# A graph kernel of four layers: layer 0 and attention in one block, with attention's first steps inside the last chunk's tail, and the key parts copied on chip

## What was changed

The key parts no longer go to memory and back: 16 copies per chunk (4 stacked parts of 4 heads, 32 partitions by 2 KB each) take them from the split tiles straight into `k_stack`. ScalarE issues them in each chunk; in the last chunk SyncE issues the 8 copies of the low part. The key is projected and split ahead of the query, each with semaphores of its own, and value and skip are projected into PSUM of their own instead of into that of query and key. The memory for `k_parts` is gone.

Layer 0 and attention share one block, one set of PSUM tiles (`m.pairs`) and semaphores that stay; SBUF tiles of the two overlap and are guarded by waits. The last chunk's steps are handed to attention as functions, and stand between attention's first steps on each engine. In the code below, `behind` in ScalarE's part is the function of the code before; `NCH` is 8, `NS`, `HEADS` and `PARTS` are 4. Renamed semaphores, the order in which SBUF tiles are declared, and the places where `sem` and tiles are entered are left out.

```diff
--- before.py
+++ after.py
@@ -187,24 +186,26 @@
...
-        acc = [bank(f"acc{k}", 2) for k in range(2)]
-        node = bank("node")
-        proj = bank("proj", 2)
...
+        acc = m.pairs[0:2]
+        node, vs_acc = m.pairs[2][:, 0:CW], m.pairs[2]
+        proj = m.pairs[3]
...
-        block = ctx.enter_context(nc.Block())
+        block = m.block
...
@@ -226,7 +227,14 @@
             weights += [(m.b_ih[:, gate:gate + 1], one_col(t["L2_gnn_b_ih"][rows])),
                         (m.b_hh[:, gate:gate + 1], one_col(t["L2_gnn_b_hh"][rows]))]
         W_ALL = 16 * len(weights)
-        K_STEPS = 8 + NORM_STEPS + 4
+        K_STEPS = 8 + NORM_STEPS + 3
+        K_ALL = 16 * 4 * HEADS
+
+        def stack_k(engine, e, s):
+
+            for h in range(HEADS):
+                engine.dma_start(m.k_stack[s * HC:(s + 1) * HC, h, bass.ts(e, CW)].bitcast(F32),
+                                 (high, low)[s // 2][h * HC:(h + 1) * HC, 1, :].bitcast(F32)).then_inc(k_loaded, 16)
 
         def each(engine, body):
 
@@ -235,7 +243,6 @@
             with engine.Fori(1, NCH // 2) as j:
                 for k in range(2):
                     body(j * 2 + k, k, j * 2 + (k - 1), False)
-            body(None, 0, NCH - 1, False)
 
         @block.sync
         def _(sp):
...
@@ -282,6 +289,8 @@
 
             def turn_h(e):
                 pe.wait_ge(h_ready, e + 1)
+                if not (isinstance(e, int) and e == 0):
+                    pe.wait_ge(vs_out, e)
                 for b in range(CB):
                     last = pe.transpose(node[:, b * P:(b + 1) * P], h_c[:, b, :], m.ident[:])
                 last.then_inc(h_turned, 1)
@@ -291,14 +300,13 @@
                 if isinstance(e, int) and e == 0:
                     pe.wait_ge(weights_out, 1)
                 else:
-                    pe.wait_ge(vs_out, e)
-                pe.matmul(proj[:, 0:CW], w_q[:], h_t[:], start=True, stop=True).then_inc(qk_ready, 1)
-                pe.matmul(proj[:, CW:2 * CW], w_k[:], h_t[:], start=True, stop=True).then_inc(qk_ready, 1)
+                    pe.wait_ge(q_split, e)
+                pe.matmul(proj[:, CW:2 * CW], w_k[:], h_t[:], start=True, stop=True).then_inc(k_ready, 1)
+                pe.matmul(proj[:, 0:CW], w_q[:], h_t[:], start=True, stop=True).then_inc(q_ready, 1)
 
             def project_vs(e):
-                pe.wait_ge(qk_split, 2 * e + 2)
                 for b in range(CB):
-                    last = pe.matmul(proj[:, b * 2 * D:(b + 1) * 2 * D], h_t[:, b * P:(b + 1) * P], w_vs[:],
+                    last = pe.matmul(vs_acc[:, b * 2 * D:(b + 1) * 2 * D], h_t[:, b * P:(b + 1) * P], w_vs[:],
                                      start=True, stop=True)
                 last.then_inc(vs_ready, 1)
 
...
@@ -316,9 +324,17 @@
                 if opening:
                     turn_weights()
 
+            def last_turn():
+                turn_h(NCH - 1)
+
+            def last_projections():
+                project_qk(NCH - 1)
+                project_vs(NCH - 1)
+
             pe.wait_ge(ones_ready, 1)
             pe.wait_ge(ident_ready, 1)
             each(pe, body)
+            m.last.turn, m.last.project = last_turn, last_projections
 
         @block.scalar
...
@@ -347,22 +363,33 @@
                     act.wait_ge(h_turned, e + 1)
                     act.activation(h_t[:], node[:], ACT.Copy).then_inc(ht_ready, 1)
                 elif g == 6:
-                    for k, parts in enumerate((dram.q_parts, dram.k_parts)):
-                        act.wait_ge(qk_split, 2 * e + k + 1)
-                        for s, half in enumerate((high, low)):
-                            to = parts[:, s * HC:(s + 1) * HC, bass.ts(e, CW)]
-                            act.dma_start(to, half[:, k, :].bitcast(F32)).then_inc(qk_stored, 16)
+                    act.wait_ge(k_split, 2 * e + 2)
+                    for s in range(4):
+                        stack_k(act, e, s)
+                    store_q(e)
                 elif g == 7:
                     act.wait_ge(vs_out, e + 1)
                     act.dma_start(at(nodes(dram.skip), e), skip[:]).then_inc(skip_stored, 16)
 
-            def fetch_k(e):
-
-                act.wait_ge(qk_stored, 64 * e + 64)
-                for s in range(4):
-                    of = dram.k_parts[:, s // 2 * HC:(s // 2 + 1) * HC, bass.ts(e, CW)]
-                    act.dma_start(m.k_stack[s * HC:(s + 1) * HC, :, bass.ts(e, CW)].bitcast(F32),
-                                  of.rearrange("h s n -> s h n")).then_inc(k_loaded, 16)
+            def store_q(e):
+                act.wait_ge(q_split, e + 1)
+                for s, half in enumerate((high, low)):
+                    act.dma_start(dram.q_parts[:, s * HC:(s + 1) * HC, bass.ts(e, CW)], half[:, 0, :].bitcast(F32)).then_inc(q_stored, 16)
+
+            def last_norm():
+                behind(1, NCH - 1)
+
+            def last_h_t():
+                behind(3, NCH - 1)
+
+            def last_parts():
+                act.wait_ge(k_split, 2 * NCH - 1)
+                for s in range(2):
+                    stack_k(act, NCH - 1, s)
+                store_q(NCH - 1)
+
+            def last_skip():
+                behind(7, NCH - 1)
 
             first.squares(act, 0)
             first.root(act, 0)
...
@@ -379,16 +406,12 @@
                         first.root(act, g + 1)
                     if e is not None:
                         behind(g, e)
-                        if g == 4 and not (isinstance(e, int) and e == 0):
-                            fetch_k(e - 1)
                 if opening:
                     act.wait_ge(weights_turned, 1)
                     act.activation(m.w_gru[:], proj[:, 0:7 * P].rearrange("p (k o) -> p k o", k=7), ACT.Copy).then_inc(weights_out, 1)
 
             each(act, body)
-            fetch_k(NCH - 1)
-            for stored, n in ((x1_stored, 16), (skip_stored, 16), (k_loaded, 64)):
-                act.wait_ge(stored, n * NCH)
+            m.last.norm, m.last.h_t, m.last.parts, m.last.skip = last_norm, last_h_t, last_parts, last_skip
 
         @block.vector
...
@@ -426,21 +449,23 @@
 
             def split_qk(e, step, later):
                 if later:
-                    dve.wait_ge(qk_stored, 64 * e)
-                for k in range(2):
-                    dve.wait_ge(qk_ready, 2 * e + k + 1)
-                    if k == 0:
-                        step(dve.tensor_scalar(full[:, 0, :], proj[:, 0:CW], b_q[:], float(HC) ** -0.5, ALU.add, ALU.mult))
-                    else:
-                        step(dve.tensor_scalar(full[:, 1, :], proj[:, CW:2 * CW], b_k[:], None, ALU.add))
-                    step(dve.tensor_copy(high[:, k, :], full[:, k, :]))
-                    dve.tensor_tensor(low[:, k, :], full[:, k, :], high[:, k, :].bitcast(F32), ALU.subtract).then_inc(qk_split, 1)
+                    dve.wait_ge(k_loaded, K_ALL * e)
+                    dve.wait_ge(q_stored, 32 * e)
+                dve.wait_ge(k_ready, e + 1)
+                step(dve.tensor_scalar(full[:, 1, :], proj[:, CW:2 * CW], b_k[:], None, ALU.add))
+                dve.tensor_copy(high[:, 1, :], full[:, 1, :]).then_inc(k_split, 1)
+                dve.wait_ge(k_split, 2 * e + 1)
+                dve.tensor_tensor(low[:, 1, :], full[:, 1, :], high[:, 1, :].bitcast(F32), ALU.subtract).then_inc(k_split, 1)
+                dve.wait_ge(q_ready, e + 1)
+                step(dve.tensor_scalar(full[:, 0, :], proj[:, 0:CW], b_q[:], float(HC) ** -0.5, ALU.add, ALU.mult))
+                step(dve.tensor_copy(high[:, 0, :], full[:, 0, :]))
+                dve.tensor_tensor(low[:, 0, :], full[:, 0, :], high[:, 0, :].bitcast(F32), ALU.subtract).then_inc(q_split, 1)
 
             def add_vs(e, later):
                 dve.wait_ge(vs_ready, e + 1)
                 if later:
                     dve.wait_ge(skip_stored, 16 * e)
-                vs = proj[:].rearrange("p (b k d) -> p b k d", b=CB, k=2)
+                vs = vs_acc[:].rearrange("p (b k d) -> p b k d", b=CB, k=2)
                 bias = lambda k: b_vs[:, k * D:(k + 1) * D].unsqueeze(1).to_broadcast([P, CB, D])
                 dve.tensor_tensor(m.v[:, bass.ts(e, CB), :], vs[:, :, 0, :], bias(0), ALU.add)
...
+            def last_split():
+                split_qk(NCH - 1, last_step, True)
+
+            def last_vs():
+                add_vs(NCH - 1, True)
+
             each(dve, body)
-
-            step = Chain(dve, row_steps)
-            total, some, safe = (row_deg[:, k, :] for k in range(3))
-            dve.wait_ge(rows_act, NG // 2 * NCH)
-            dve.wait_ge(rows_dve, NG // 2 * NCH)
-            step(dve.reduce_sum(total, row_part[:].rearrange("p c b -> p b c"), AX_X))
-            step(dve.tensor_scalar(some, total, 0.0, None, ALU.is_gt))
-            step(dve.tensor_tensor(safe, total, some, ALU.mult))
-            step(dve.tensor_scalar(some, some, -1.0, 1.0, ALU.mult, ALU.add))
-            step(dve.tensor_tensor(safe, safe, some, ALU.add))
```

(133 more changed lines are left out.)

7 lines of the change are left out of this document (4 added, 3 removed).

## What the kernel has to compute

```python
h = jnp.maximum(_layernorm(x, axis=-1), 0.0)
x = x + _L0_gnn_ref(h, adj)          # (adj.T @ h) / column sums
h = jnp.maximum(_layernorm(x, axis=-1), 0.0)
x = x + _L1_gnn_ref(h, adj, ...)     # attention, 4 heads of 32, masked where adj == 0
...
def _L0_gnn_ref(X, H):
    msg = jnp.matmul(H.T, X)
    inv_deg = 1.0 / H.sum(axis=0)
    inv_deg = jnp.where(jnp.isinf(inv_deg), 0.0, inv_deg)
    return msg * inv_deg[:, None]
...
    q = (x @ Wq + bq).reshape(n, H, C)
    k = (x @ Wk + bk).reshape(n, H, C)
    v = (x @ Wv + bv).reshape(n, H, C)
    attn = jnp.einsum('nhc,mhc->hnm', q, k) / np.float32(np.sqrt(C))
    mask = adj == 0.0
...
    out = jnp.einsum('hnm,mhc->hnc', alpha, v)
    x_r = x @ Ws + bs
    beta = jax.nn.sigmoid(jnp.concatenate([out, x_r, out - x_r], axis=-1) @ Wb)
    return beta * x_r + (1.0 - beta) * out
```

## Baseline

| what | value |
|---|---|
| time, median of 3 (lowest, highest) | 2149.45 us (2149.21, 2150.45) |
| the profiled execution: time, span | 2151.55 us, 2149.8 us |
| PE busy in the span | 1989.3 us, 93% |
| DVE busy | 1716.3 us, 80% |
| ACT busy | 1541.5 us, 72% |
| POOL busy | 572.9 us, 27% |
| mean granted clock of PE | 0.981 |

### Its profile

How to read it: one execution, slowest core, us unless ns; L and a number is a source line. 1 busy time by engine, 2 the same in 40 slices (tenths; PEclk the granted TensorE clock), 3 DMA queues, 4 the chain that set the end, 5 groups by cost and what they waited for, 6 DMA issues and landing times. The chain is left out here.

```text
span 2149.8 us, 54387 instructions
## 1 busy us (share of the span) xinstructions
PE 1989.3 (93%) x19383; PEld 1692.0 (79%) x19383; DVE 1716.3 (80%) x2623; ACT 1541.5 (72%) x2097; POOL 572.9 (27%) x310
## 2 busy tenths in 40 slices
PE   7988874999999999999999999994898898999998
PEld 7977863888888888888888888883665667887887
DVE  6554454889888988988889888976877878888887
ACT  6333322888888888888888888885767776777776
POOL 1000002444454544545444454403101110000000
PEclk9999996999999999999999999997999999999999
DMA  9998966454454555455454454516678778999997
GB/s 308 287 286 278 278 214 176 133 145 132 133 144 135 136 140 135 135 142 136 133 146 131 134 144 134 138 44 215 222 251 263 241 255 295 363 365 369 368 367 256
DMA packets 357636, 446.50 MB, mean 208 GB/s; under 512 B 19664, under 2 KB 201936, under 8 KB 357584
## 3 DMA queue, kind: packets, MB, share of 16 engines
q1 hardware_dynamic: 336768, 423.69, 63.1%
q10 hardware_dynamic: 20816, 22.16, 3.9%
HBM read 361.89 MB, written 83.89 MB: 207 GB/s over the span
## 5 line engine op out<-in xcount | busy, mean ns | idle before, releaser
L822 DVE CUSTOM_DVE_ANT_0 at_probs<-at_scores,at_mask 128x1024 f32<-128x1024 f32 x512 | 618.8, 1219 | 66.2 <-PE at_scores L681 56.5
L636 POOL TENSOR_SCALAR at_mask<-at_a_in 128x1024 bf16<-128x1024 f32 x124 | 449.9, 3628 | 720.2 <-DMA at_a_in<-adj_in 473.6
L1183 DVE TENSOR_TENSOR ll_a_low<-ll_a_in,ll_a_high 128x1024 fp32r<-128x1024 f32 x384 | 472.0, 1266 | 93.9 <-ACT ll_a_high L1118 80.0
L696 PE MATMUL at_turned<-ident,at_probs 128*128 128x128 f32 x4096 | 518.8, 275 | 3.1 <-ACT at_probs L768 2.8
L696 PEld LDWEIGHTS at_turned<-ident,at_probs 128*128 128x128 f32 x4096 | 460.3, 141 | 65.1 <-issue 28.6
L768 ACT ACTIVATE at_probs<-at_probs,at_neg 128x2048 f32<-128x2048 f32 x256 | 509.3, 1995 | 0.0
L773 ACT ACTIVATE at_probs<-at_turned 128x1024 f32<-128x1024 f32 x384 | 394.3, 1027 | 140.6 <-PE at_turned L696 140.2
L1118 ACT ACTIVATE ll_a_high<-ll_a_in 128x1024 fp32r<-128x1024 f32 x384 | 395.9, 1055 | 91.6 <-PE ll_acc L1050 91.6
L681 PE MATMUL at_scores<-k_stack_sb,at_q_in 128*128 128x512 f32 x1024 | 363.8, 437 | 2.6 <-DVE at_top L822 2.6
L1048 PE MATMUL ll_acc<-ll_a_high,ll_h_high 128*128 128x512 f32 x768 | 317.3, 413 | 37.4 <-DVE ll_a_low L1183 23.0
L1049 PE MATMUL ll_acc<-ll_a_low,ll_h_high 128*128 128x512 f32 x768 | 303.1, 395 | 0.0
(11 more groups left out here) (172 smaller groups left out, 1482.2 us busy)
## 6 DMA issues: line engine op xcount, KB each, us to landing
ll_a_in<-adj_t SPq DMA_DIRECT2D x256, 512.0 KB, 5.0
l_a_in<-adj_in SPq DMA_DIRECT2D x64, 1024.0 KB, 12.6
at_a_in<-adj_in SPq DMA_DIRECT2D x128, 512.0 KB, 5.3
adj_t<-at_stage SPq DMA_DIRECT2D x128, 512.0 KB, 3.8
ll_a_in<-adj_in SPq DMA_DIRECT2D x128, 512.0 KB, 6.9
k_stack_sb<-k_parts ACTq DMA_DIRECT2D x32, 256.0 KB, 7.4
at_q_in<-q_parts SPq DMA_DIRECT2D x256, 32.0 KB, 3.8
l_x<-x_in SPq DMA_DIRECT2D x8, 256.0 KB, 9.1
```

What stands on the lines that cost most here:

```text
L636: pool.tensor_scalar(mask[:, k, c * SW:(c + 1) * SW], a_in[:, c * SW:(c + 1) * SW], 0.0, HIDE, ALU.is_equal, ALU.mult).then_inc(mask_ready, 1)
L696: last = pe.transpose(turned[p % 2][:, r * P:(r + 1) * P], probs[:, h, p * WIDE + r * P:p * WIDE + (r + 1) * P], m.ident[:])
L822: dve.tensor_tensor_reduce(out=probs[:, h, part], in0=scores[p % 2][:], in1=mask[:, k, part], scale=1.0, scalar=HIDE / 2, op0=ALU.add, op1 ...
L1183: dve.tensor_tensor(a_low[:, g % SPLITS], a_in[:, g % RING], a_high[:, g % SPLITS].bitcast(F32), ALU.subtract)\
```

## Forecast, written ahead of the run

The prediction took a chain of dependent steps and a barrier, with no engine full, as the bound. It summed 20.7 us at the passage and 5 us in layer 0 to 25.7 us, forecasting 2123 us, range 2111 to 2132.

## On the chip

New time over old: 0.9853, so faster.

| | before | after |
|---|---|---|
| time, median (lowest to highest) | 2149.69 us (2149.21 to 2150.45, 4 runs) | 2119.39 us (2113.88 to 2120.05, 4 runs) |
| ratio to before | | 0.9853, 95% interval 0.9836 to 0.987 |
| span of the profiled execution | 2149.8 us | 2117.4 us |
| last matmul of layer 0 ends, near | 309.7 us | 285.4 us |
| first unit turns its probabilities | 368.21 us | 335.80 us |

A forecast was written before the change was run, and what follows sets the result against it.

The forecast's parts named there:

- The bound: Where the change acts, no engine is full; a chain of dependent steps runs, then starts again behind a barrier.
- The term for layer 0: Layer 0: key copies spare 4 of 22.16 MB on ScalarE's queue, 15 us of transfer time, counted as 5 us saved.
- The cut: Layer 0: 15 us counted as 5, for other causes of idle queues at borders and ScalarE's 16 copies (7.1 us).
- Its fear: Layer 0's chunk borders: small copies delay ScalarE's row sums, 7 chunks lose over 4 us each, 2157 us; slower 0.05.
- The term for the passage: From layer 0 to attention: without memory trip and barrier, first unit at 347.5 instead of 368.2 us, 20.7 us saved.
- Three sizes: Passage: 8 copies at 0.45 us, first store about 329; fourth stage copy ends 10 us later, 339; first unit 347.5.
- the steps named: Passage, behind the fourth stage copy: the score (about 1 us), four mask steps of 1.22 us, the exponential of 2 us.

## Review

### Why the prediction was right, and where its terms missed

The forecast was 2123 us with a range of 2111 to 2132 us, a sum of 20.7 us saved at the passage to attention and 5 us in layer 0. The kernel takes 2119.39 us. The number holds; neither term does.

**The main cause.** The change makes the kernel 30.3 us faster (2149.69 to 2119.39 us) mostly inside layer 0, not at the passage to attention: 24.3 us against 8.1 us in the traces. What held layer 0 up was the key's trip through memory on ScalarE's DMA queue, beside the stream of adjacency loads. TensorE waited 29.3 us for that stream before and 8.3 us after. With the key's stores and loads issued by GpSimd on another queue, all bytes unchanged, the seven chunks between the first and the last messages took 247.9 us instead of 264.2 us; with the key loads cut to a quarter of their bytes they took 237.4 us; the changed kernel takes 239.8 us. So 16.3 us can be had without sparing a byte. Of the 8.1 us that are left, 6.0 us stand in the second chunk, where TensorE starved and the granted clock fell to 0.50 for some 4 us.

**By what way the trip held layer 0 up is only in part shown.** ScalarE also sums the rows of every other group of the adjacency, which gives the ring's buffers back. At five of the seven borders one store's issue on its queue took 6.1 to 8.3 us, and the sum behind it came late. But SyncE, which refills the ring, waited for ScalarE's sums for only 5.3 us before and 9.5 us after the change. The rest, the loads landing 13.6 us behind their issue instead of 10.3 us, is not traced to a cause, and no run tells ScalarE's own time from the queue's.

**The copies need their order.** Put into the kernel before with the query's stores ahead of them, the on-chip copies brought 7.5 of layer 0's 24.4 us. In the changed kernel, with only that order turned (the two query stores issued ahead of the copies), the seven chunks took 256.7 us and the kernel 2132.4 us: 16.9 us of the gain were gone. Here the late sums are the cause that the trace shows: SyncE waited 26.0 us for them instead of 9.5 us.

**The bound was misread.** The prediction held that no engine is full where the change acts, and looked at the chain of steps behind the last matmul. That chain is there, but the same copies also act in all eight chunks, where the DMA engines were busy 89 to 94% of the time before the change and the stream of adjacency loads sets the pace.

**The term for layer 0: forecast 5 us, measured 24.3 us.** The prediction took 15 us of transfer time as what the copies spare, and cut it to 5, since gaps at the borders would have other causes. The cut was the wrong step: moving the trip to another queue, with no transfer spared, already won 16.3 us. The other reason for the cut, 16 copies at 7.1 us per chunk, was too small a size (10.5 us measured), and yet no loss came of it in the order that the change has.

**Its fear had the sign wrong.** The strongest way to a slower kernel was that 16 small copies per chunk hold ScalarE up and starve the ring. ScalarE does spend 10.5 us on them, but from the second border on it stands 10.9 to 11.5 us ahead of its first sum of a chunk, where it stood 12.0 to 14.7 us before (at the first border it is the other way, 14.7 us against 11.0 us). The fear is real in the other order: with the query stores first, ScalarE stood 16.1 to 17.4 us at those borders.

**The term for the passage: forecast 20.7 us, measured 8.1 us.** Reckoned from the last messages, the first unit was to come 12.6 us earlier than it did. Three sizes failed. SyncE's first store of turned rows goes out 3.4 us later than reckoned, as the key is split 2 us later and 8 copies take 5.3 us to issue instead of 3.6. From that store to the end of the fourth stage copy it takes 14.7 us, not 10: the store lands 11 us behind its issue, where before the change the next stage copy started 5.1 us behind it. And from there to the first unit it takes 13.0 us, not 8.5 (of which the steps named make 7.9): the probabilities are ready after 8.9 us, but TensorE has the scores of the second unit ahead of the first unit in its program, and VectorE works out the row degrees (329.59 to 332.12 us) before it masks them.

**What held the passage was an order, not the copies.** With the first two stores and the loads behind them issued ahead of the 8 key copies, the passage took 36.4 us: 20.1 us less than before the change, and the kernel 2104.56 us. That this is near the 20.7 us forecast is chance, as the forecast was for the order with the copies first. The copies had stood in front of stores that could go out 12.6 us earlier, and the first score could not use the copies before the stage copies behind those stores were done. So the one block was worth little as it was ordered: with the on-chip copies alone in the kernel before, barrier kept, the passage took 51.0 us, and the one block brought it to 48.5 us; with the stores first it brings it to 36.4 us.

**Why the sum held all the same.** That was luck: the time came within the range because 5 + 20.7 = 25.7 us lies near 24.3 + 8.1 = 32.4 us. One term was 19 us too small and the other 13 us too large, so the time alone confirms neither.

The Trainium skill, in "DMA: Bandwidth & Descriptors", section "Issuing engines are not separate DMA queues", says that DMAs started by different engines run on the same 16 DMA engines, and that to start them on several engines saves only the sequencer's time, which is "usually small relative to the DMA itself". In this case one store's issue held ScalarE for 8.25 us at a border, and the same bytes issued by GpSimd made seven chunks 16.3 us shorter. So the effect was not small here, though no run shows how much of it was ScalarE's own time.

### What to carry to other kernels

A trip through memory on a queue beside a stream can cost more than its bytes: here 16.3 of 24.4 us came back with all bytes kept. An engine that issues DMAs and also frees the buffers of a stream has to be back in time: read the length of each issue on its queue, and then how long the engine that refills the ring waited for it, since a late step that nobody waits for costs nothing (5.3 us of waits before the change, 26.0 us with the query stores first). What is ready first should be issued first, and a transfer that nobody waits for should not stand ahead of one that lets the next step begin; two such swaps moved this kernel by 13 and 15 us. When two stages share a gain, measure each from a mark that all kernels have, since a right sum can hide two wrong terms.

### What the runs showed of the hardware

- The first three stores of 256 KB at one border took 0.55 us each to issue on ScalarE's queue, the fourth, behind them and 1 MB of loads, 8.25 us; with the loads at a quarter of the bytes the fourth took 2.23 us, and at the first border, with no loads ahead, 0.70 us.
- A copy of 64 KB from 32 partitions to 32 partitions took 0.64 us to issue, more than a load of 256 KB from memory to the same tile (0.45 us).
- The key's trip issued by GpSimd let the DMA engines move 303 to 324 GB/s in three windows of 36 us, where they moved 274 to 280 GB/s with ScalarE issuing it.
- A starved stretch (TensorE busy 2.06 of 4 us) was followed by one with a granted clock of 0.58, so most of it ran at the lower level, 1.2 GHz.
